# Softplus of a selective scan with |x| and max(x, 0) taken from PSUM by ScalarE

**Profile.** The page is one execution under the profiler, slowest core; times in us unless marked ns, Lnnn a source line. Parts: engine busy times, 40 slices in busy tenths (PEclk is TensorE's granted clock), DMA queues, the critical chain, the costliest instruction groups (busy, mean ns, idle before and its releaser), DMA issues.

```text
span 508.6 us, 7099 instructions
## 1 busy us (share of the span) xinstructions
PE 457.5 (90%) x2372; PEld 234.8 (46%) x2372; DVE 444.6 (87%) x517; ACT 383.0 (75%) x698; POOL 347.4 (68%) x183
## 2 busy tenths in 40 slices
PE   3694789998989899999999998989899898999997
PEld 3552444354545444444444444544444443366655
DVE  6997587999999999989998999999999999847555
ACT  3475587989798989888798989798989887845530
POOL 0343167787888888887878787888888897744100
PEclk9995579999999999999999999999999999999999
DMA  8505624444445454444555555546444555464201
GB/s 265 162 1 175 253 89 165 171 165 171 167 165 211 158 210 165 180 189 178 203 189 210 194 187 192 196 177 228 162 189 166 191 223 204 117 175 133 70 8 43
DMA packets 24147, 85.17 MB, mean 167 GB/s; under 512 B 3629, under 2 KB 13998, under 8 KB 15662
## 3 DMA queue, kind: packets, MB, share of 16 engines
q1 hardware_dynamic: 22082, 81.31, 44.4%
q0 software_dynamic: 1152, 3.15, 2.1%
q10 hardware_dynamic: 876, 0.26, 0.2%
HBM read 80.90 MB, written 3.80 MB: 167 GB/s over the span
## 4 chain that ended last, share of the span: by engine, by line
PE 39%; ACT 28%; DVE 24%; issue 7%; DMA 1%; POOL 1%; SPq 0%; DVEq 0%; POOLq 0%; ACTq 0%
PE ps L1263 14%; DVE big L943 12%; ACT big L567 11%; ACT ps L583 10%; PE ps L1242 5%; PE ps L1340 5%; DVE bd L919 4%; PE ps L1222 3%; PE ps L1208 2%; ACT dut L557 2%; DVE big L759 2%; ACT xe L544 2%; ACT xe L542 1%; PE ps L1353 1%; PE ps L1169 1%
## 5 line engine op out<-in xcount | busy, mean ns | idle before, releaser
L469 POOL TENSOR_TENSOR big<-big 128x1024 f32<-128x1024 f32 x128 | 300.9, 2365 | 58.1 <-DVE big L943 55.8
L943 DVE TENSOR_TENSOR_SCAN big<-ps,carry,big 128x512 f32<-128x512 f32 x192 | 237.1, 1269 | 10.0 <-ACT ps L583 9.2
L1263 PE MATMUL ps<-big,cf 128*128 128x512 f32 x512 | 240.5, 602 | 0.4 <-POOL big L469 0.4
L583 ACT ACTIVATE ps<-dl,na 128x512 f32<-128x512 f32 x256 | 176.1, 694 | 23.5 <-DVE big L943 22.9
L567 ACT ACTIVATE big<-ps 128x512 f32<-128x512 f32 x252 | 135.2, 591 | 23.0 <-PE ps L1242 23.0
L1263 PEld LDWEIGHTS ps<-big,cf 128*128 128x128 f32 x512 | 91.7, 190 | 107.2 <-issue 99.5
L1242 PE MATMUL ps<-bd,dut 32*128 32x256 f32 x1024 | 78.0, 421 | 25.0 <-ACT big L567 21.7
L1242 PEld LDWEIGHTS ps<-bd,dut 32*128 32x128 f32 x1024 | 48.9, 194 | 75.0 <-ACT big L567 44.8
L943 DVE TENSOR_TENSOR_SCAN big<-ps,big 128x512 f32<-128x512 f32 x64 | 75.8, 1212 | 6.8 <-ACT ps L583 6.7
L919 DVE TENSOR_TENSOR bd<-ps,cf 128x512 f32<-128x512 f32 x64 | 42.6, 669 | 5.3 <-PE ps L1242 4.0
L459 POOL TENSOR_TENSOR du<-dl,u 128x512 f32<-128x512 f32 x15 | 19.1, 1272 | 26.4 <-DVE dl L911 26.4
(11 more groups left out here) (182 smaller groups left out, 351.6 us busy)
## 6 DMA issues: line engine op xcount, KB each, us to landing
big<-crow SPq DMA_DIRECT2D x64, 1024.0 KB, 4.7
big<-wsum SPq DMA_DIRECT2D x24, 128.0 KB, 2.0
big<-wsum POOLq DMA_DIRECT2D x24, 128.0 KB, 2.4
big<-tokrow SPq DMA_DIRECT2D x2, 1024.0 KB, 7.2
big<-wr SPq DMA_DIRECT2D x1, 2048.0 KB, 12.0
wsum<-big SPq DMA_DIRECT2D x1, 2048.0 KB, 7.6
wes<-wsum SPq DMA_DIRECT2D x16, 128.0 KB, 4.2
h_t<-z SPq DMA_DIRECT2D x8, 128.0 KB, 2.2
```

The source lines that it names most:

```text
L469: pool.tensor_tensor(pv[:, at % NPV], hb[:, s % 2, 2 * j:2 * j + 2, :], cr[:, blk % NCR, n:n + 2, :], ALU.mult).then_inc(p_done, 1)
L583: act.activation(ps[:, AB + st % NA, :], dl[:, s % 3, :], ACT.Exp, scale=na[:, k * N + n:k * N + n + 1]).then_inc(a_ready, 1)
L943: dve.tensor_tensor_scan(h, way(ps[:, AB + st % NA, :]), h, initial, ALU.mult, ALU.add).then_inc(scan_done, 1)
L1263: pe.matmul(ps[:, YB, :], con("cen128"), pv[:, at % NPV, w, :], start=False, stop=stop).then_inc(sum_done, 1)
```

**Starting point.**

| | before |
|---|---|
| median of three runs | 508.42 us |
| the profiled execution, its own time | 510.32 us |
| its span in the profile | 508.6 us |
| granted TensorE clock, mean of the span | 0.969 of full speed |
| PE busy | 457.5 us (90%) |
| DVE (VectorE) busy | 444.6 us (87%) |
| ACT (ScalarE) busy | 383.0 us (75%) |
| POOL (GpSimd) busy | 347.4 us (68%) |
| shares of the chain that ended last, by engine | PE 39%, ACT 28%, DVE 24%, issue 7% |
| `ACT xe L544` and `ACT xe L542` in that chain | 2% and 1% |

**Task.**

```python
dts = jnp.einsum('bkrl,kdr->bkdl', dts, dt_w)
A = -jnp.exp(A_logs.astype(jnp.float32)).reshape(K_, DI_, N_)
...
delta = jax.nn.softplus(dts + dt_b[None, :, :, None])
...
def step(h, inp):
    dt, ut, bt, ct = inp
    h = jnp.exp(dt[..., None] * A) * h + (dt * ut)[..., None] * bt[:, :, None, :]
    y = jnp.einsum('bkdn,bkn->bkd', h, ct)
    return (h, y)
```

**Change tried.** Softplus is now computed as max(x, 0) + ln(1 + exp(-|x|)). ScalarE reads the bank of x twice: once for |x| into `xe` (`magnitude`), once for max(x, 0) into `dl` (`positive`). The bias is added in both reads. Exp has a scale of -1. VectorE's clamp is gone, and its last step adds `xe` to `dl`, both in SBUF. `magnitude` stands at the step of the segment at which the clamp stood, `positive` one step later. `positive` also waits until the product that read the same third of `dl` is done.

```diff
@@ -536,10 +535,23 @@
             act.preload_act_table_set("natural_log_exp_and_others")
 
 
+            def magnitude(s):
+
+                k = segment(s)[1]
+                act.wait_ge(x_ready, s + 1)
+                opt_ge(act, x_delta, s, s > 0)
+                act.activation(xe[:], ps[:, dt_bank[s], :], ACT.Abs, bias=chn(f"dt_b{k}")).then_inc(x_abs, 1)
+
+            def positive(s):
+
+                k = segment(s)[1]
+                opt_ge(act, x_du, s - 2, s > 2)
+                act.activation(dl[:, s % 3, :], ps[:, dt_bank[s], :], ACT.Relu, bias=chn(f"dt_b{k}"))
+
             def softplus(s):
 
-                act.wait_ge(x_min, s + 1)
-                act.activation(xe[:], xe[:], ACT.Exp).then_inc(x_exp, 1)
+                act.wait_ge(x_abs, s + 1)
+                act.activation(xe[:], xe[:], ACT.Exp, scale=-1.0).then_inc(x_exp, 1)
                 act.wait_ge(x_exp, s + 1)
                 act.activation(xe[:], xe[:], ACT.Ln, bias=1.0).then_inc(x_ln, 1)
 
@@ -628,7 +640,11 @@
                         act.wait_ge(q_w, q + 1)
                         act.activation(fa[:, q, :], ps[:, early_var[q], :], ACT.Relu, bias=chn("bi")).then_inc(q_f0, 1)
 
+            magnitude(0)
+            positive(0)
             softplus(0)
+            magnitude(1)
+            positive(1)
             copy_dut(0)
             softplus(1)
             act.wait_ge(neg_a, 1)
@@ -652,6 +668,10 @@
                         copy_dut(1)
                     if n == 4 and s > 0 and s % (2 * CQ) != CQ:
                         take_y(s - 1)
+                    if n == (5 if s == 0 else 3) and s + 2 < NSEG:
+                        magnitude(s + 2)
+                    if n == (6 if s == 0 else 4) and s + 2 < NSEG:
+                        positive(s + 2)
                     if n == (6 if s == 0 else 5) and s + 2 < NSEG:
                         softplus(s + 2)
                     for step, t, i, g in copies(s):
@@ -862,21 +882,12 @@
             dve.tensor_scalar(pmean[:, 3:4], pmean[:, 2:3], -1.0 / E, None, ALU.mult).then_inc(wou_step, 1)
             dve.wait_ge(wou_step, 2)
             dve.tensor_scalar(wou[:, E:2 * E], wou[:, 0:E], pmean[:, 3:4], None, ALU.add).then_inc(wou_step, 1)
-            def clamped(s):
-
-                k = segment(s)[1]
-                dve.wait_ge(x_ready, s + 1)
-                opt_ge(dve, x_delta, s, s > 0)
-                dve.tensor_scalar(xe[:], ps[:, dt_bank[s], :], chn(f"dt_b{k}"), XMAX,
-                                  ALU.add, ALU.min).then_inc(x_min, 1)
-
             def copy_raw(i):
 
                 dve.wait_ge(raw_ready, i + 1)
                 dve.tensor_copy(f36[:, i * 1024:(i + 1) * 1024], ps[0:FR, raw_banks[i], :].bitcast(BF16)
                                 ).then_inc(raw_copied_v, 1)
 
-            clamped(0)
             copy_raw(2)
             copy_raw(3)
             dve.tensor_copy(brh[:], br[:]).then_inc(bias_step, 1)
@@ -906,10 +917,8 @@
 
             def delta(s):
 
-                k = segment(s)[1]
                 dve.wait_ge(x_ln, s + 1)
-                dve.scalar_tensor_tensor(dl[:, s % 3, :], ps[:, dt_bank[s], :], chn(f"dt_b{k}"),
-                                         xe[:], ALU.add, ALU.max).then_inc(x_delta, 1)
+                dve.tensor_tensor(dl[:, s % 3, :], dl[:, s % 3, :], xe[:], ALU.add).then_inc(x_delta, 1)
 
 
             def diagonal(s, i):
@@ -965,7 +974,6 @@
             delta(0)
             dve.wait_ge(x_delta, 1)
             dve.tensor_tensor(du[:, 0, :], dl[:, 0, :], u[:, tokens(0)], ALU.mult).then_inc(x_du, 1)
-            clamped(1)
             for g in (1, 3):
                 copy_b0(0, g)
             for g in (1, 3):
@@ -979,8 +987,6 @@
                         diagonal(1, n)
                     if n == 0 and 0 < s < NSEG - 1:
                         diagonal(s + 1, 3)
-                    if n == (5 if s == 0 else 3) and s + 2 < NSEG:
-                        clamped(s + 2)
                     if n == (8 if s == 0 else 7) and s + 2 < NSEG:
                         delta(s + 2)
                     if n == (12 if s == 0 else 11) and s + 2 < NSEG:
```

More of the change, by code:

```diff
@@ L45 @@
 EPS = 1e-5
-XMAX = 39.0
 Q = T // HC
@@ L266, in bass_lm_tower @@
         xz_ready, xz_done = sem("xz_ready"), sem("xz_done")
-        x_ready, x_min, x_exp, x_ln, x_delta, x_du = (sem(n) for n in (
-            "dt_ready", "dt_clamped", "dt_exp", "dt_ln", "delta", "du"))
+        x_ready, x_abs, x_exp, x_ln, x_delta, x_du = (sem(n) for n in (
+            "dt_ready", "dt_abs", "dt_exp", "dt_ln", "delta", "du"))
         dut_ready, dut_copied, bt_ready, d_built = (sem(n) for n in (
```

**Effect.** The kernel now needs 3.2% more time.

| | before | after |
|---|---|---|
| median | 508.96 us (4 runs, 508.05 to 510.58) | 525.42 us (4 runs, 523.42 to 527.15) |
| ratio, 95% interval | | 1.0316 (1.0285 to 1.0346) |
| the profiled execution, its own time | 510.32 us | 523.42 us |
| its span | 508.6 us | 521.7 us |
| ScalarE busy | 383.0 us | 400.9 us |

The change makes the kernel slower by 16.5 us between the medians, and by 15.6 us against the median of 19 further runs of the kernel before (509.79 us). The page of the changed kernel: span, busy times, the chain by engine and by line, and the group of scans with a carry (count, busy us, mean ns, idle time before and who ended it).

What follows compares the result with a forecast made beforehand. The prediction took a ring of waits with 9.4 us of gapless ScalarE work per segment as the bound: 508.4 us plus 16.0 us (1.14 us in 14 segments) plus about 1.1 us at the start gives 525.5 us, range 516.5 to 530.

Steps and rivals of the forecast that it cites:

- a ring of waits: Segment loop: waits between engines, not any full engine, set the time; a followed segment takes 24.4 us.
- a gapless part on ScalarE: Segment loop, from the decay bank freed by the second scan to TensorE's next burst: 9.4 us of back-to-back ScalarE work.
- The relief of VectorE: Segment loop: removing the 730 ns clamp and cheapening its last step only lengthens VectorE's idle time, so gains nothing.
- The rival: Segment loop: VectorE, about 95% busy, is the real limit; about 498 us; faster by over 0.5% given 0.08.
- The price in a segment: ScalarE's stretch after the decays of steps 3 and 4: two operations cost 2 x 0.57 = 1.14 us per segment.
- The start: Kernel start: the first segment's two new operations precede its Exp on ScalarE, adding about 1.1 us.
- The first segment: First of the 14 segments that prepare another: charged the same 1.14 us as the rest, within the 16.0 us.

**Why the prediction was right, but for its terms for the start and the first segment.**

The main cause: the change puts two more operations into a piece of ScalarE's queue that the loop waits for. From the decay released by the second scan of a segment to the eviction copies that free the banks for TensorE's next burst, ScalarE works without a gap, 9.38 us before the change and 10.54 us after it. The chain that ends last has that stretch in full in eleven of the 14 segments that prepare another, and in part in two more. The kernel went from 508.96 to 525.42 us, a ratio of 1.0316 (1.0285 to 1.0346).

**What bounds the loop.** The prediction said that a ring of waits does, with a gapless part on ScalarE in it, and that no engine's total does. This held, in all of these segments but the first. With the same number of operations added to the kernel before, results unused, at the same two steps it took 528.22 us; at two steps where ScalarE had been waiting it took 509.57 us against 509.79 us, although ScalarE was then busy for 278.9 of 305 us of the loop (80 to 385 us), more than in the changed kernel (263.1 us). The engine totals would have misled. The Trainium skill, in "Perfetto Trace Analysis", section "Identifying the Most-Contended Engine", says of engines other than TensorE to look for the highest occupancy and to work on that engine first. Here VectorE was busy for 290.7 of the 305 us, and the runs do not bear that out for this loop: taking an operation of 0.73 us in each segment from it gained nothing that can be measured.

**The relief of VectorE.** The prediction priced it at zero, since neither the clamp nor the last step of the softplus was on the chain in the stretch that it had followed. With the clamp left out and nothing added to ScalarE, the kernel took 510.57 us, a ratio of 1.0014 (0.999 to 1.0038). The rival, that VectorE's 0.73 us in 14 segments are worth 10 us, is excluded. But in two segments, where the second direction of a sequence begins, the clamp does stand on the chain for 0.64 us. Each of them got 0.20 us shorter without it, although the Exp there took 0.06 us longer. In the changed kernel VectorE's scans waited 29.6 us for decays between 80 and 385 us, where they had waited 12.6 us.

**The price in a segment.** Predicted 2 x 0.57 = 1.14 us, measured 1.16 us in the chain, and 1.15 to 1.19 us in ten of the 13 intervals from one Exp of the softplus to the next. With only one of the two operations on ScalarE, and VectorE's load put back, the stretch was 9.96 us and the kernel took 516.3 us. In the two segments just named the price was 0.91 us: there another path, over VectorE's scans and the clamp, ends later than ScalarE's by 1.16 - 0.91 = 0.25 us. The prediction had allowed for segments whose chain runs another way.

**The start: a term that missed.** The prediction added 1.1 us because the first |x| and max(x, 0) now stand ahead of the first Exp. The traces show 0.02 us at the first copy behind them. ScalarE's timeline at the start, before and after (a bracket is the idle time ahead of an operation):

```profile
41.99 0.63 ACT L542 ACTIVATE xe<-xe 128x512 f32<-128x512 f32 x1
...
48.35 0.60 ACT L557 ACTIVATE dut<-ps 128x512 f32<-128x512 f32 x1 [5.07 <-PE ps L1208]
```
```profile
41.45 0.69 ACT L543 ACTIVATE xe<-ps,ch 128x512 f32<-128x512 f32 x1
42.03 0.68 ACT L549 ACTIVATE dl<-ps,ch 128x512 f32<-128x512 f32 x1
42.60 0.63 ACT L554 ACTIVATE xe<-xe 128x512 f32<-128x512 f32 x1
...
46.48 0.69 ACT L543 ACTIVATE xe<-ps,ch 128x512 f32<-128x512 f32 x1 [2.59 <-DVE dl L921]
47.06 0.68 ACT L549 ACTIVATE dl<-ps,ch 128x512 f32<-128x512 f32 x1
48.37 0.60 ACT L569 ACTIVATE dut<-ps 128x512 f32<-128x512 f32 x1 [0.63 <-PE ps L1214]
```

ScalarE had 5.07 us of idle time there. The first `delta` on VectorE had the work ahead of it in VectorE's own queue to wait for: it starts at 45.71 us, and at 45.62 us before. Both pairs of new operations fit into the idle time; the copy that follows starts at 48.37 us against 48.35. The prediction took the place of the operations for their cost without asking what ended last there, which is just what it had asked in the loop.

**The first segment: a term counted once too often.** The prediction charged 1.14 us in 14 segments. In the first one the chain of either kernel runs over TensorE's bursts and not through the softplus, so two operations more on ScalarE are not paid for in full. The full stretch of the second segment is entered at 90.89 us in the changed kernel. In the kernel with the two unused operations in ScalarE's gaps, whose granted clock in the first segment was nearly the same (1.00 and 0.55 from 56 to 62 and from 62 to 68 us, against 0.94 and 0.62), it is entered at 90.61 us. So start and first segment together cost some 0.3 us, where the prediction had 2.2.

No table load was added for the two new functions. The Trainium skill says in "ScalarE: Activation LUTs", section "Table sets: the hidden batching unit", that relu and abs are in every table set. The trace agrees: both kernels have four loads, the last of them, 1.28 us long, ahead of the first |x| or Exp and none behind it, and the Exp starts 0.57 us after the max(x, 0).

**The sum.** The forecast was 525.5 us, 17.1 us more than 508.4. Without the term for the start it is 508.4 + 16.0 = 524.4 us. By the traces, eleven segments at 1.16 us, two at 0.91 and 0.3 for what lies ahead of them make 14.9 us. The closeness to the measured 525.42 us therefore owes something to chance: the terms that were too large by some 2 us are smaller than the spread of the runs (523.42 to 527.15), and part of this spread is TensorE's clock. The profiled execution of the changed kernel is 13.1 us longer than that of the kernel before. From the first Exp of the loop to the last it is 13.7 us longer, but up to there it is shorter: this Exp starts at 71.9 us and not at 72.7, although the two operations stand ahead of it too. There TensorE's granted clock differed (stretches before and then after; behind the length, the busy us of PE, PEld, DVE, ACT and POOL, the clock, the DMA share and GB/s):

```profile
56.00:62.00 6.00, 5.32 (x29) 3.72 (x28) 2.49 (x4) 2.11 (x4) 1.27 (x1) 0.50 0.82 343
62.00:68.00 6.00, 2.76 (x22) 1.83 (x24) 5.32 (x7) 5.50 (x12) 2.89 (x2) 0.50 0.00 0
```
```profile
56.00:62.00 6.00, 3.73 (x38) 2.67 (x41) 4.13 (x6) 3.86 (x8) 1.80 (x2) 0.94 0.84 356
62.00:68.00 6.00, 3.54 (x29) 1.93 (x22) 5.83 (x6) 5.03 (x10) 4.17 (x2) 0.62 0.01 3
```

This is not the change's doing, as far as the runs tell: the mean clock varies between executions of one kernel. The kernel before had spans of 505.9 to 508.0 us in eight executions at a mean clock of 0.98 (median 506.65), and of 508.2 to 509.8 us in eight at 0.969 or 0.97 (median 509.2). Of the four runs of the changed kernel one had 0.980 and a span of 521.7 us, two had 0.968 and spans of 525.2 and 525.5 us. So at like clock the difference is 15.1 us in the first case, close to the 14.9 us of the traces, and 16.2 us in the second. Why it is larger there stays open, as the profile kept of the changed kernel is the one at 0.980.

**What to carry to other kernels.**

Before work is moved from one engine to another, look where in its queue the receiving engine will hold it: in this loop the same two ScalarE operations cost 18 us in a gapless stretch of the chain and nothing a few steps away, where ScalarE was waiting for others. The share of busy time showed neither; the chain and the idle times in front of single operations did. Ask the same of every term of the sum, the start of the kernel too: an operation ahead of another one delays nothing if what consumes the result is held up by something else.

**What the runs showed of the hardware that was not expected.**

A ScalarE read of 128x512 from PSUM with a bias for each partition took 687 ns (the |x|), and one from SBUF with such a bias 710 to 725 ns, written as bf16; the Exp from SBUF without a bias took 648 ns, and from PSUM with one 708 ns. So the bias, not PSUM, looks like the dearer part of the longer Exp. Two groups of the kernel before differ only in the bias and in the tile that they write. They are one function (Silu) on one line, reading PSUM, with a bias for each partition and without:

```profile
L532 ACT ACTIVATE u<-ps,ch 128x512 f32<-128x512 f32 x8 | 4.7, 701 | 2.9 <-PE ps L1148 2.9
L532 ACT ACTIVATE z<-ps 128x512 f32<-128x512 f32 x8 | 4.2, 643 | 0.4 <-PE ps L1148 0.4
```

The bias is worth 58 ns there, nearly all of the 60 ns by which the Exp grew.

TensorE's clock in the first segment and, in one kernel, in the middle of the loop was below full speed, and by different amounts from one profiled execution to the next. At 0.50, the lower of its two levels, from 56 to 68 us the kernel before started the first Exp of the loop at 72.67 us. The kernel with two unused operations in ScalarE's gaps, at 1.00 and 0.55 in the two halves of that time, started it at 70.68 us, 2.0 us earlier. For comparisons below half a per cent this is as large as the effect that is looked for.
